# Copying out a Sobel quarter ahead of D, and moving constants and statistics, in a fused convolution kernel

**Trace summary.** One profiled execution on the slowest core, in us unless ns is written; L12 is line 12 of the kernel. 1 busy time (PEld: TensorE's weight loads), 2 busy tenths in 40 slices (PEclk: granted clock), 3 DMA queues, 4 the chain that ended last, 5 costly groups with the idle time before them and its releaser, 6 DMA issues.

```text
span 294.8 us, 5208 instructions
## 1 busy us (share of the span) xinstructions
PE 243.9 (83%) x2256; PEld 218.5 (74%) x2256; DVE 257.1 (87%) x221; ACT 130.0 (44%) x202; POOL 15.9 (5%) x35
## 2 busy tenths in 40 slices
PE   0127999979996999719999999999999967898793
PEld 0126799868894559709989999998989856866682
DVE  0899989999957968999999999999999998997820
ACT  2374677956915500650446232341611425235743
POOL 2000000003300100120100101010101000000000
PEclk9999999996555999987999999999999999899999
DMA  7910000008990240397330071548610030000123
GB/s 228 364 44 0 0 6 3 2 0 158 199 209 10 54 90 0 80 204 144 71 73 2 0 144 36 109 94 192 124 22 0 0 108 37 2 0 0 47 96 145
DMA packets 6758, 22.84 MB, mean 77 GB/s; under 512 B 2768, under 2 KB 3024, under 8 KB 4944
## 3 DMA queue, kind: packets, MB, share of 16 engines
q0 software_dynamic: 2160, 13.63, 23.2%
q1 hardware_dynamic: 4288, 8.16, 8.5%
q10 hardware_dynamic: 288, 0.72, 0.8%
HBM read 6.79 MB, written 2.10 MB: 30 GB/s over the span
## 4 chain that ended last, share of the span: by engine, by line
DVE 60%; PE 25%; issue 8%; DMA 2%; ACT 2%; SPq 0%; DVEq 0%; ACTq 0%
DVE ring L898 31%; PE psum L1115 7%; PE psum L1146 6%; DVE coef L637 5%; PE psum L1232 4%; DVE first_two L981 4%; PE psum L1156 3%; DVE stats L911 3%; DMA ring<-in_x 2%; DVE coef L941 2%; PE psum L1093 2%; PE psum L1063 2%; ACT coef L369 2%; DVE coef L906 2%; DVE lo_s L722 2%
## 5 line engine op out<-in xcount | busy, mean ns | idle before, releaser
L898 DVE TENSOR_TENSOR ring<-coef,state 128x2048 f32<-128x2048 f32 x51 | 113.5, 2288 | 5.0 <-PE psum L1156 4.7
L1156 PE MATMUL psum<-mats,ring 128*128 128x128 f32 x816 | 98.1, 280 | 13.3 <-DVE ring L898 13.2
L1156 PEld LDWEIGHTS psum<-mats,ring 128*128 128x128 f32 x816 | 92.9, 145 | 17.0 <-DVE ring L898 16.6
L369 ACT ACTIVATE state<-psum 128x1024 f32<-128x1024 f32 x36 | 35.1, 1028 | 87.0 <-PE psum L1156 72.7
L637 DVE SCALAR_TENSOR_TENSOR coef<-coef 128x2048 f32<-128x2048 f32 x16 | 36.6, 2290 | 6.4 <-PE psum L1115 5.5
L1115 PEld LDWEIGHTS psum<-coef,state 32*128 32x128 f32 x672 | 27.2, 253 | 1.6 <-issue 1.6
L1115 PE MATMUL psum<-coef,state 32*128 32x64 f32 x672 | 27.8, 340 | 0.0
L369 ACT ACTIVATE coef<-psum 128x512 f32<-128x512 f32 (+1 forms) x22 | 17.2, 789 | 13.1 <-PE psum L1115 9.2
L1232 PE MATMUL psum<-hi,dense_m 128*128 128x512 f32 x48 | 19.4, 404 | 0.5 <-DVE lo L947 0.5
L1232 PE MATMUL psum<-lo,dense_m 128*128 128x512 f32 x48 | 18.9, 393 | 0.0
L369 ACT ACTIVATE coef<-coef 128x2048 f32<-128x2048 f32 (+1 forms) x10 | 17.6, 1781 | 2.4 <-DVE coef L820 2.3
(11 more groups left out here) (130 smaller groups left out, 278.1 us busy)
## 6 DMA issues: line engine op xcount, KB each, us to landing
first_two<-coef POOLq DMA_DIRECT2D x7, 1024.0 KB, 7.3
coef<-coef POOLq DMA_DIRECT2D x4, 1024.0 KB, 9.0
coef<-in_x SPq DMA_DIRECT2D x2, 1024.0 KB, 5.9
coef<-in_wide_taps SPq DMA_DIRECT2D x3, 384.0 KB, 7.9
ring<-in_x SPq DMA_DIRECT2D x2, 512.0 KB, 6.7
ring<-in_x SPq DMA_DIRECT2D x1, 1024.0 KB, 10.2
out<-coef SPq DMA_DIRECT2D x2, 512.0 KB, 3.1
out<-coef SPq DMA_DIRECT2D x4, 256.0 KB, 2.9
```

The source lines that it names most:

```text
L369: return nc.scalar.activation(dst, src, func, **kw)
L898: V.tensor_tensor(wc(ring[:, slot, :]), wc(coef[:, t, a, :]), h_at(t, k, dw, dc), ALU.mult)\
L1156: ins = mm(slot_ap(name)[:, (j % 8) * 128:(j % 8) * 128 + 128], src[:, j * 128:j * 128 + 128], ident, is_transpose=True, start=first and j ...
```

**Starting point.**

- time, median of 3 (lowest, highest): 296.47 us (295.97, 297.54)
- profiled execution, its span: 296.63 us, 294.8 us
- mean granted clock of TensorE: 0.935
- busy: PE, DVE, ACT: 243.9, 257.1, 130.0 us
- chain that ended last: DVE, PE, issue: 60%, 25%, 8%
- first sum of x, second sum of x start: 7.00, 8.79 us
- constants on VectorE: root to scales; shifts: 9.93 to 11.81; 14.22 to 15.97 us
- matmuls of the third Sobel quarter (gx, half 1): 60.31 to 62.50 us
- last Sobel quarter and the small alpha matmul end: 64.65 us
- VectorE waits for the depthwise convolution of half 1: 5.51 us, to 90.55 us
- divergence of half 1 on TensorE: 92.74 to 110.05 us
- four bn_stats of 256 elements: 2.24 us

**Computes.**

```python
def network(x):                                   # x: (8, 32, 32, 64) f32, NHWC
    x = x + L0(gn(x)); return x + L1(gn(x))

def gn(v, G=32, eps=1e-5):                        # per batch element and pair of channels
    g = v.reshape(B, H, W, G, C // G)
    m, s = mean(g, (1, 2, 4)), var(g, (1, 2, 4))
    return ((g - m) / sqrt(s + eps)).reshape(v.shape)

def L0(s0):
    g, g1 = relu(bn(dwconv(s0, wg))), relu(bn(dwconv(s0, wg1)))     # depthwise 3x3
    gy, gx = sobel(s0)                                              # reflect padding
    Dx, Dy = 1 / (gy * gy / 4 + 1), 1 / (gx * gx / 4 + 1)
    E = (divergence of g over W and g1 over C) * 0.2
    D = 1 / (1 + 2 * Bx + 2 * By)                                   # Bx, By = 0.2 * Dx, Dy
    for _ in range(5):                                              # h, h0 start as s0
        h_next = D * (c0 * h0 - 2 * E * h + four neighbours of h by their coefficients) + D * 0.4 * s0
        h0, h = h, h_next
    return relu(bn(h))

def L1(v):                                        # W ternary times alpha
    return relu(conv3x3(v, alpha * ternary(W)) + b)
```

**Change tried.** In ScalarE's program the copy (with square) of `gx_1_0` moves from behind `d_of(0)` to in front of it. On VectorE the batch norm constants are computed before the sums of x instead of between them, the centring and the squares. The six small matrices are loaded from the queue of x behind its first tile, no longer from ScalarE's queue. Each Newton step has three operations instead of four. In the second group norm one bn_stats takes two interleaved batch elements, whose statistics it keeps apart; bn_aggr is gone, and the two image halves are put together by two accumulating matmuls for the mean and two for the variance.

```diff
...
         wred = sb("wred", [128, 8])
-        stats = sb("stats", [128, BT, 2, 6])
-        mv = sb("mv", [128, TILES, BT, 2])
+        stats = sb("stats", [128, TILES, 2, BT, 3])
         minus1 = sb("minus1", [128, 1])
-        gn2 = sb("gn2", [128, TILES, 6, BT])
+        gn2 = sb("gn2", [128, TILES, 5, BT])
+        spreads = sb("spreads", [128, TILES, 2, BT])
         psum = ctx.enter_context(nc.psum_tensor("psum", [128, SLOTS, HALF], f32))
...
                 sp.dma_start(half(x_in[0], h), x_nat[0][:, :, h * HALF:(h + 1) * HALF]).then_inc((x_loaded[0], x_loaded0b)[h], 16)
+            sp.dma_start(mats[:, :, :].rearrange("p m n -> p (m n)"), matrices).then_inc(mats_in, 16)
             for q in range(2):
...
             act.dma_start(bn[:, :, :].rearrange("p k n -> p (k n)"), norms).then_inc(bn_in, 16)
-            act.dma_start(mats[:, :, :].rearrange("p m n -> p (m n)"), matrices).then_inc(mats_in, 16)
             nc.scalar.preload_act_table_set("natural_log_exp_and_others")
...
             sobel_square(1, 0, 1)
+            sobel_square(1, 1, 0)
             d_of(0)
-            sobel_square(1, 1, 0)
             sobel_square(1, 1, 1)
...
                 then(V.tensor_tensor(a, y, y, ALU.mult))
-                then(V.tensor_tensor(a, a, v, ALU.mult))
-                then(V.tensor_scalar(a, a, -0.5, 1.5, ALU.mult, ALU.add))
+                then(stt(a, a, -0.5, v, ALU.mult, ALU.mult))
                 if wide:
...
                     dst = dst.rearrange("p (n e) -> p n e", e=2)
-                then(V.tensor_tensor(dst, y, a, ALU.mult))
+                then(stt(dst, a, 1.5, y, ALU.add, ALU.mult))
...
             ask_rsqrt(V.tensor_scalar(rs_in[:, :], var, BN_EPS, None, ALU.add))
-            sum_x(0, 0)
-            sum_x(0, 1)
             rsqrt(128, NORMS, var)
...
                 .then_inc(scales_ready, 1)
-            mean_of(0)
-            centre(0)
             then(V.tensor_tensor(mean, mean, gamma, ALU.mult))
...
                 .then_inc(shift_ready, 1)
+            sum_x(0, 0)
+            sum_x(0, 1)
+            mean_of(0)
+            centre(0)
             sum_squares(0)
...
                     x1 = half(coef[:, t, 2, :], h).rearrange("p (j h b) -> p j h b", b=BT, h=H)
-                    for b in range(BT):
-                        ins = V.bn_stats(stats[:, b, h, :], x1[:, :, :, b])
-                then(ins)
-                for b in range(BT):
-                    ins = V.bn_aggr(mv[:, t, b, :], stats[:, b, :, :].rearrange("p a s -> p (a s)"))
-                signal(ins, mv_ready, t + 1)
+                    for b in range(0, BT, 2):
+                        V.bn_stats(stats[:, t, h, b:b + 2, :].rearrange("p b s -> p (b s)"), x1[:, :, :, b:b + 2])\
+                            .then_inc(mv_ready, 1)
...
-                wait_job(dve, f"mean2_{t}")
-                frees(V.tensor_copy(gn2[:, t, 0, :], slot_ap(f"mean2_{t}")[:, 0:BT]), f"mean2_{t}")
-                wait_reader(dve, f"mean2_{t}")
-                then(V.tensor_tensor(gn2[:, t, 1, :], mv[:, t, :, 0], gn2[:, t, 0, :], ALU.subtract))
-                then(V.tensor_tensor(gn2[:, t, 1, :], gn2[:, t, 1, :], gn2[:, t, 1, :], ALU.mult))
-                signal(V.tensor_tensor(gn2[:, t, 2, :], mv[:, t, :, 1], gn2[:, t, 1, :], ALU.add), q_ready, t + 1)
+                name = f"mean2_{t}"
+                wait_job(dve, name)
+                both = slot_ap(name)[:, 0:BT].unsqueeze(1).broadcast_to([128, 2, BT])
+                d = spreads[:, t, :, :]
+                then(stt(d, both, -0.5, stats[:, t, :, :, 1], ALU.mult, ALU.add))
+                then(V.tensor_tensor(d, d, d, ALU.mult))
+                signal(stt(d, stats[:, t, :, :, 2], 1.0 / (HALF // BT), d, ALU.mult, ALU.add), q_ready, t + 1)
+                frees(V.tensor_scalar(gn2[:, t, 0, :], slot_ap(name)[:, 0:BT], 0.5, None, ALU.mult), name)
...
                 rsqrt(128, BT, gn2[:, t, 3, :],
-                      V.tensor_scalar(rs_in[:, 0:BT], slot_ap(f"var2_{t}")[:, 0:BT], GN2_EPS, None, ALU.add))
+                      V.tensor_scalar(rs_in[:, 0:BT], slot_ap(f"var2_{t}")[:, 0:BT], 0.5, GN2_EPS, ALU.mult, ALU.add))
+                wait_reader(dve, f"mean2_{t}")
                 leave(f"var2_{t}")
...
             def group_mean2(t):
-                pe.wait_ge(mv_ready, t + 1)
-                small(f"mean2_{t}", BT, pairavg, mv[:, t, :, 0])
+                pe.wait_ge(mv_ready, 4 * (t + 1))
+                mm(take(f"mean2_{t}")[:, 0:BT], pairavg, stats[:, t, 0, :, 1], start=True, stop=False)
+                mm(slot_ap(f"mean2_{t}")[:, 0:BT], pairavg, stats[:, t, 1, :, 1], start=False, stop=True).then_inc(pe_job, 1)
...
                 pe.wait_ge(q_ready, t + 1)
-                small(f"var2_{t}", BT, pairavg, gn2[:, t, 2, :])
+                mm(take(f"var2_{t}")[:, 0:BT], pairavg, spreads[:, t, 0, :], start=True, stop=False)
+                mm(slot_ap(f"var2_{t}")[:, 0:BT], pairavg, spreads[:, t, 1, :], start=False, stop=True).then_inc(pe_job, 1)
```

**Estimate beforehand.** In the middle, TensorE leading to ScalarE was taken as the path. 296.5 less 10.5 (clock, wait and start) and 2.0 (tail) gave 284.0 us; it predicted 284.3 us, between 281.5 and 291.5 us.

**After the run.** The edit saved 4.6% of the run time.

| | before | after |
|---|---|---|
| time, median of 4 runs (lowest, highest) | 297.0 us (295.97, 297.98) | 283.39 us (282.29, 284.37) |
| span of the profiled execution | 294.8 us | 282.6 us |
| mean granted clock | 0.935 | 0.967 |
| busy: PE, DVE, ACT | 243.9, 257.1, 130.0 us | 235.3, 251.6, 130.0 us |

The ratio is 0.9541, 95% interval 0.9487 to 0.9595: 13.6 us less.

The account below looks back on a forecast made before the run.

Parts of the forecast that it names:

- The wait of 2.2 us between the last small matmul and the convolution goes: Batch half 1's depthwise matmuls, waiting for the third Sobel quarter's copy behind D, start at 64.7 instead of 66.9: 2.2 us.
- The gap brought the clock down, and without it the clock holds: Half 1's depthwise convolution: with the gap closed, full clock holds and TensorE ends the convolution some 9 us sooner.
- The divergence starts near 82.2 us and all is 10.5 us sooner from there: ScalarE's reciprocal, matrices and copies let the divergence start near 82.2 instead of 92.7; 10.5 us including the start.
- The start: Kernel start: constants move into the wait for x, squares' reduction waits less, root is shorter; 1.7 us, part of 10.5.
- The tail: Second group norm: bn_aggr and small operations go, bn_stats saves 0 to 1 us per half, one matmul added; about 2 us.
- If the clock falls all the same: Half 1's convolution still loses its clock: only 1.7 + 2.2 + 2 = 5.9 us gained, 290.6 us; one case in three.

**Why the prediction was right.**

The main cause of the 13.6 us: TensorE keeps its full clock (2.4 GHz, granted 1.00) through the depthwise convolution of batch half 1, where before it fell to half (1.2 GHz, granted 0.50) at 68.5 us and stayed there for all the rest. The first 192 matmuls of it take 5.59 us in place of 10.01. With the copy of the third Sobel quarter moved ahead of D and nothing else, the kernel before went from 297.6 to 288.7 us, four times the 2.2 us of waiting that the move takes away; with that copy put back behind D, the kernel after went from 283.4 to 291.4 us.

- **The wait of 2.2 us between the last small matmul and the convolution goes.** Right: the convolution starts 4.35 us sooner, 2.0 of them by the start of the kernel.
- **The gap brought the clock down, and without it the clock holds (9.8 us for 336 matmuls in place of 18.0).** The result is right, and the 336 took 9.84 us in the two runs in which nothing stopped them (10.15 in the kernel after). The mechanism was half of the condition. The gap alone does it: with GpSimd's accumulating transfers kept out of the way and the gap of 2.2 us left, three of four executions of the kernel before took 298.2 to 298.8 us at a mean clock of 0.93, and the one of them with a timeline fell at 68.5 us. But closing the gap is not enough. With the gap filled by nine other matmuls the clock held for 168 matmuls, then TensorE stopped for 2.64 us with no semaphore to wait for, the clock fell, and the time stayed at 296.5 us. The packet with its next 16 KB of instructions had come at 73.3 us, behind 5 us of a 1 MB accumulating transfer. With the gap filled and those transfers kept away, the same kernel took 288.1 us.
- **That the change meets the second condition is luck.** The prediction doesn't know of it. The convolution now starts 4.35 us sooner and the transfer 2.6 us, so the packet passes at 65.1 us and the transfer begins at 65.6. The packet after that one did come late, at 71.3 us, as the transfer had ended, and TensorE stopped for 0.25 us, until 73.75; the clock held.
- **The divergence starts near 82.2 us and all is 10.5 us sooner from there.** It started at 81.06, and what follows came 10.47 us sooner. The agreement is of two misses that cancel: TensorE ended the convolution 14.0 us sooner and not some 9, and ScalarE, whose copies set the start, was done 1.1 us sooner than forecast; but the clock fell in TensorE's longer wait ahead of the divergence (4.64 us) and came back 5.5 us into it, in place of 3.1, so the divergence took 18.5 us for 17.3 and gave back 1.2 us of 11.7.
- **The start, 1.7 us.** Measured 1.98: the sums of x ended 0.4 us later, the centring started at the same time (11.88 against 11.94), and the squares were reduced from 14.23 on in place of 16.00.
- **The tail, 2 us.** Measured 1.1 us along the path (11.58 sooner at the last copy, 10.48 at the first residual); the last store, which the change doesn't touch, was 0.6 us shorter in the profiled execution. The parts were there: bn_stats 0.95 us less for each image half, bn_aggr's 0.42 us gone. For batch half 0 they were worth 2.42 us on VectorE, and 1.94 us went into a new wait for the small matmul of the mean, which stands in TensorE's order behind 16 transposes. For batch half 1 that matmul stands behind the dense matmuls, of which the first four ran at half clock (0.63 to 0.77 us for 0.39 to 0.48), and VectorE waited 2.20 us for it.
- **If the clock falls all the same, 290.6 us.** The kernel after with the quarter put back took 291.4 us, but by another road than the one foretold: its gap of 1.6 us left the clock alone in the profiled execution, and a stop of 2.69 us for instructions brought it down. With the transfers kept away, three of four executions of it took 282.7 to 284.3 us in spite of the gap; the fourth took 294.25 us at a mean clock of 0.928.

The start and the tail are read from the two timelines; no run has one of them alone.

The short stops are most likely of the same kind. With the quarter moved alone, the clock fell at 76.5 us behind a stop of 0.50 us. That stop and the one of 0.25 us in the kernel after both come when TensorE has started 1729 instructions, and the two long ones (2.64 and 2.69 us) at 1473: 256 apart. The packets before the short ones landed at 74.9 and 72.3 us, as the 1 MB transfer had ended, and in all four TensorE went on 1.3 to 1.5 us after the landing.

Not settled: why a gap of 2.2 us let one of four executions through, and one of 1.6 us seems to have stopped one of four; and why the clock held behind 0.25 us and not behind 0.50. Nor is it settled that every execution of the kernel before loses its clock at the gap: none of 24 was faster than 295.6 us, but of 20 whose mean clock is known six had a mean of 0.947 to 0.948, which is that of the kernel with the gap filled (0.948 in the profiled execution, clock down at the stop), and the others 0.925 to 0.936. Those six may have passed the gap and fallen at the stop; they have no timeline here.

**What to carry to other kernels.**

Cost a short wait of TensorE by the clock level of the stretch that follows it, above all where that stretch is one of small tiles in which, as here, the clock does not come back: 2.2 us of waiting cost 8.9. Look for a second stop with no releaser ("issue") behind the first, and for a large transfer that starts just before it: a stretch with many small instructions needs its instruction packets, and here one came at 73.3 us behind such a transfer and at 69.5 us without it. And time gained on an engine ahead of a wait for another is first to be looked up in the other's order: of 2.42 us gained by shorter statistics, 1.94 us became waiting.

**What was not expected of the hardware.**

- Instructions can be late: 16,384 bytes of TensorE's instructions came behind a 1 MB accumulating transfer within the core's memory, and TensorE stood still for 2.64 us (gap filled) and 2.69 us (quarter put back). With the transfers kept away the packets came 3.7 us apart at full clock (67.1 and 70.8 us) and 6.7 us apart at half (70.5 and 77.2 us). In the kernel before, where TensorE ran at half clock, the packet came only at 73.7 us, behind the same transfer, and there was no such stop.
- In the depthwise matmuls (32 rows by 64 columns) the clock stayed where it was: at full for 13.9 us in the kernel after (with one stop of 0.25 us), at half for 21.9 us in the kernel before, with TensorE busy without a break. In the divergence, with 128 rows by 512 columns, it came back after 3.1 us in the kernel before and 5.5 us in the kernel after.
- One bn_stats over two interleaved batch elements of 256 values each (512 in all) took about 0.65 us, where one over 256 took 0.56: for two elements 0.65 in place of 1.12 us.
